# Eight-layer transformer kernel on one Trainium2 core: the int8 attention loop in periods of four units

## The diff under test

The loop steps by periods of four units in place of single units. In a period TensorE does the weighted values of the period before, a first small task, two transpositions, the scores of the next period, two more transpositions, and a second small task. VectorE does four maxima, small tasks, its copies, then what it takes of small tasks; ScalarE does four exponents, its copies, then small tasks. VectorE copies the first unit of each period, and the second too in two periods of four; ScalarE copies the rest. `probs` has four buffers instead of three. The normalisation of the rows for batches 1 to 3 and the addition of `bo` move from VectorE to GpSimd, the latter straight onto the residual. The scores wait for the queries of their own row tile only.

```diff
-SUM_AT = TB * H2 + 12
-
-
 def misc_steps():
 
-    U = TB * H2
-    tasks = {}
+    G = TB * H2 // HG
+    first, second = {}, {}
     for b in range(B):
         if b + 1 < B:
-            for at, kind, a in ((0, "k", 0), (6, "k", 1), (14, "x", 0), (16, "q", 0),
-                                (18, "v", 0), (22, "turn", 0), (28, "turn", 1), (30, "v", 1)):
-                tasks[b * U + at] = (kind, b + 1, a)
+            for p, kind, a in ((0, "v", 0), (2, "v", 1), (4, "q", 0)):
+                first[b * G + p] = (kind, b + 1, a)
+            for p, kind, a in ((0, "k", 0), (1, "k", 1), (3, "x", 0), (5, "turn", 0), (7, "turn", 1)):
+                second[b * G + p] = (kind, b + 1, a)
         for j in range(TB):
-            for at, kind in ((20, "o"), (24, "back"), (26, "y")):
-                tasks[b * U + j * H2 + at] = (kind, b, j)
-    tasks[SUM_AT] = ("sum", 1, 0)
-    return tasks
+            p = b * G + (j + 1) * G // TB
+            first[p + 1] = ("o", b, j)
+            second[p + 2] = ("back", b, j)
+            first[p + 3] = ("y", b, j)
+    first[G + 6] = ("sum", 1, 0)
+    return first, second
...
-        VECTOR_AT = {13: 0, 16: 5, 17: 6, 18: 7, 19: 8, 20: 9, 24: 10, 25: 11}
+        VECTOR_AT = {5: (0,), 6: (5, 6), 7: (7, 8, 9), 8: (10, 11)}
...
+        def by_vector(u):
+            return u % HG == 0 or u % HG == 1 and u // HG % 4 >= 2
+
+        def copies(u):
+
+            n = sum(by_vector(i) for i in range(u + 1))
+            return u + 1 - n, n
...
             def rows(b, j):
                 t = b * TB + j
-                link(nc.vector.tensor_scalar(xn[:, j, :], resid[:, t, :], mv[:, t, 0:1], rstd[:, t:t + 1], ALU.subtract, ALU.mult))
+                if b:
+                    dve.wait_ge(xn_ready, t - TB + 1)
+                else:
+                    link(nc.vector.tensor_scalar(xn[:, j, :], resid[:, t, :], mv[:, t, 0:1], rstd[:, t:t + 1], ALU.subtract, ALU.mult))
                 row_scales(xn[:, j], row["xmax"][:, t:t + 1], row["xs"][:, t:t + 1], row["xinv"][:, t:t + 1], xinv_ready)
...
+            def add_rows(t):
                 dve.wait_ge(y_taken, t + 1)
-                link(nc.vector.tensor_tensor(y[:], y[:], bo[:], ALU.add))
-                dve.wait_ge(dve_chain, chain[0])
+                dve.wait_ge(bo_added, t + 1)
                 nc.vector.tensor_tensor(resid[:, t, :], y[:], resid[:, t, :], ALU.add).then_inc(y_added, 1)
+
+            def moments(t):
                 dve.wait_ge(y_added, t + 1)
...
-            for s in range(UT + 12):
-                b, at = s // U, s % U
-                kind, tb, a = tasks.get(s - 1, (None, 0, 0))
-                if s < UT:
-                    maximum(s)
-                if s >= 2 and s % 2 and s - 2 < UT:
-                    take_probs(s - 2)
+            for p in range(PERIODS + 6):
+                b, at = p // G, p % G
+                if p < PERIODS:
+                    for u in range(p * HG, (p + 1) * HG):
+                        maximum(u)
+                for late, step in ((1, add_rows), (2, moments)):
+                    kind, tb, a = first.get(p - late, (None, 0, 0))
+                    if kind == "y":
+                        step(tb * TB + a)
+                if b + 1 < B:
+                    if at in (0, 1):
+                        rows(b + 1, at)
+                    if at in (2, 3):
+                        clip_rows(b + 1, at - 2)
+                kind, tb, a = second.get(p, (None, 0, 0))
+                if kind == "back":
+                    clip_output(tb * TB + a)
+                if p < PERIODS:
+                    for u in range(p * HG, (p + 1) * HG):
+                        if by_vector(u):
+                            take_probs(u)
+                kind, tb, a = first.get(p, (None, 0, 0))
                 if kind == "v":
                     take_values(tb, a)
                 if kind == "q":
@@ -2096,18 +2126,11 @@
                     add_output(tb, a)
                 if kind == "sum":
                     ahead.mean(dve, sums)
-                if 0 < b < B and at in VECTOR_AT:
-                    if at == 13:
-                        dve.wait_ge(moments_ready, b * TB)
-                    ahead.row_vector(dve, b - 1, VECTOR_AT[at])
-                if b + 1 < B:
-                    if at in (8, 9):
-                        rows(b + 1, at - 8)
-                    if at in (10, 12):
-                        clip_rows(b + 1, (at - 10) // 2)
-                if tasks.get(s + 1, (None,))[0] == "back":
-                    _, tb, a = tasks[s + 1]
-                    clip_output(tb * TB + a)
+                for pair in range(B - 1):
+                    for k in VECTOR_AT.get(p - (pair + 1) * G, ()):
+                        if k == 0:
+                            dve.wait_ge(moments_ready, (pair + 1) * TB)
+                        ahead.row_vector(dve, pair, k)
...
+            def rows(b):
+                for j in range(TB):
+                    t = b * TB + j
+                    if t == TB:
+                        pool.wait_ge(ln_ready, 1)
+                    pool.wait_ge(x16_ready, t - TB + 1)
+                    nc.gpsimd.tensor_scalar(xn[:, j, :], resid[:, t, :], mv[:, t, 0:1], rstd[:, t:t + 1], ALU.subtract, ALU.mult).then_inc(xn_ready, 1)
+
+            def add_bo(b):
+                for j in range(TB):
+                    t = b * TB + j
+                    if b:
+                        pool.wait_ge(xn_ready, t - TB + 1)
+                    else:
+                        pool.wait_ge(x16_ready, t + 1)
+                    nc.gpsimd.tensor_tensor(resid[:, t, :], resid[:, t, :], bo[:], ALU.add).then_inc(bo_added, 1)
+
             half = 9 * PIECES // 2
-            for b in range(3):
-                add_biases(b)
-            ahead.row_gpsimd(pool, 0)
-            quantise(0, half, 54)
-            add_biases(3)
-            ahead.row_gpsimd(pool, 1)
-            quantise(half, 2 * half, 88)
-            ahead.row_gpsimd(pool, 2)
+            add_biases(0)
+            pool.wait_ge(w_loaded, w_count)
+            rows(1)
+            for b in range(B):
+                add_bo(b)
+                if b + 1 < B:
+                    add_biases(b + 1)
+                if b + 2 < B:
+                    rows(b + 2)
+                if b:
+                    ahead.row_gpsimd(pool, b - 1)
+                if b == 1:
+                    quantise(0, half, 60)
+                if b == 2:
+                    quantise(half, 2 * half, 94)
...
-                if u >= 3:
-                    act.wait_ge(probsT_psum, u - 2)
-                nc.scalar.activation(probs[:, u % 3], masked[:, u % 4], ACT.Exp, bias=negmax[:, u:u + 1], scale=-1.0).then_inc(probs_ready, 1)
+                if u >= 4:
+                    act.wait_ge(probsT_psum, u - 3)
+                nc.scalar.activation(probs[:, u % 4], masked[:, u % 4], ACT.Exp, bias=negmax[:, u:u + 1], scale=-1.0).then_inc(probs_ready, 1)
...
-            for s in range(UT + 12):
-                b, at = s // U, s % U
-                kind, tb, a = tasks.get(s - 1, (None, 0, 0))
-                if s < UT:
-                    exponent(s)
-                if s >= 2 and s % 2 == 0 and s - 2 < UT:
-                    take_probs(s - 2)
-                if s % 3 == 0 and 2 <= s // 3 < 2 + 3 * PIECES:
-                    ahead.size(act, s // 3 - 2)
-                if 0 < b < B and at == 14:
+            for p in range(PERIODS + 4):
+                b, at = p // G, p % G
+                if p < PERIODS:
+                    for u in range(p * HG, (p + 1) * HG):
+                        exponent(u)
+                if p and p % NG == 0 and p <= PERIODS:
+                    take_heads(p // NG - 1)
+                if p < PERIODS:
+                    for u in range(p * HG, (p + 1) * HG):
+                        if not by_vector(u):
+                            take_probs(u)
+                kind, tb, a = first.get(p, (None, 0, 0))
+                if kind == "o":
+                    round_output(tb * TB + a)
+                if b + 1 < B and at in (1, 2):
+                    round_rows(b + 1, at - 1)
+                if 1 <= p <= 3 * PIECES:
+                    ahead.size(act, p - 1)
+                if at == 5 and 0 < b < B:
                     ahead.row_scalar(act, b - 1, 0)
+                kind, tb, a = second.get(p, (None, 0, 0))
                 if kind == "k":
                     take_keys(tb, a)
                 if kind == "x":
@@ -2226,14 +2283,6 @@
                     take_turn(tb, a)
                 if kind == "back":
                     take_back(tb * TB + a)
-                if b + 1 < B and at in (9, 10):
-                    round_rows(b + 1, at - 9)
-                if tasks.get(s + 1, (None,))[0] == "o":
-                    _, tb, a = tasks[s + 1]
-                    take_heads(tb * TB + a)
-                if tasks.get(s + 2, (None,))[0] == "back":
-                    _, tb, a = tasks[s + 2]
```

(80 more changed lines are left out.)

## The computation

```python
x = x + _L2_xattn_ref(_layernorm(x, axis=-1), ctx_2048, mask_BxSxS2_ff0, ...)   # x (4, 256, 256), ctx (4, 512, 256)

def _dyn_quant(x):
    s = jnp.maximum(jnp.max(jnp.abs(x), axis=-1, keepdims=True) / 127.0, EPS)
    return jnp.clip(jnp.round(x / s), -127.0, 127.0), s

def _w8a8_linear(x, w, b):
    qx, sx = _dyn_quant(x)
    qw, sw = _quant_weight(w)
    return jnp.einsum('bnc,oc->bno', qx, qw) * (sx * sw[:, 0]) + b

q = _w8a8_linear(x, wq, bq).reshape(B, N, H, D).transpose(0, 2, 1, 3)      # H = 16, D = 16
k = (cond @ wk.T + bk).reshape(B, L, H, D).transpose(0, 2, 1, 3)
v = (cond @ wv.T + bv).reshape(B, L, H, D).transpose(0, 2, 1, 3)
scores = jnp.einsum('bhnd,bhld->bhnl', q, k) * inv_sqrt_d + mask[:, None]
attn = jax.nn.softmax(scores, axis=-1)
o = jnp.einsum('bhnl,bhld->bhnd', attn, v).transpose(0, 2, 1, 3).reshape(B, N, C)
return _w8a8_linear(o, wo, bo)
```

## Where the time went without the edit

| what | before |
|---|---|
| median of 3 runs | 1931.81 us |
| profiled execution, its own time | 1924.42 us |
| span of the profiled execution | 1922.3 us |
| mean granted TensorE clock | 0.976 |
| busy in the span: PE, DVE, ACT, POOL | 1754.0, 1143.4, 979.6, 346.7 us |
| first to last exponent of this loop start at | 967.2 and 1174.7 us |

### Its profile

One profiled execution on the slowest core, in us unless ns is written; L12 is line 12 of the kernel. 1 busy time (PEld: TensorE's weight loads), 2 busy tenths in 40 slices (PEclk: granted clock), 3 DMA queues, 4 the chain that ended last, 5 costly groups with the idle time before them and its releaser, 6 DMA issues. The chain is left out here.

```text
span 1922.3 us, 28607 instructions
## 1 busy us (share of the span) xinstructions
PE 1754.0 (91%) x9993; PEld 1195.8 (62%) x10004; DVE 1143.4 (59%) x2651; ACT 979.6 (51%) x1895; POOL 346.7 (18%) x356
## 2 busy tenths in 40 slices
PE   5899999999999999998688886589999999998998
PEld 3455556875885786686445554456757667576555
DVE  4533247657766665776767786866565565654432
ACT  2211147757656656655666665446566475563110
POOL 1032213004024022211100440820020110200212
PEclk9899999999999999999899998899999999998999
DMA  6044120000000000002200001240000000000210
GB/s 255 12 148 141 36 78 1 1 1 11 1 1 12 1 1 1 1 1 88 90 1 13 2 1 73 94 124 1 1 12 1 11 1 1 1 1 1 75 36 33
DMA packets 21772, 65.60 MB, mean 34 GB/s; under 512 B 2960, under 2 KB 6000, under 8 KB 19200
## 3 DMA queue, kind: packets, MB, share of 16 engines
q1 hardware_dynamic: 21632, 63.79, 9.5%
HBM read 62.43 MB, written 1.34 MB: 33 GB/s over the span
## 5 line engine op out<-in xcount | busy, mean ns | idle before, releaser
L847 PE MATMUL l1x_ps_o<-l1x_probsT,l1x_v 128*128 128x128 f32 x1408 | 178.0, 275 | 0.0
L847 PEld LDWEIGHTS l1x_ps_o<-l1x_probsT,l1x_v 128*128 128x128 f32 x1408 | 167.4, 192 | 1.4 <-issue 1.4
L731 ACT ACTIVATE l1x_probs<-l1x_ps_s,l1x_small 128x640 f32<-128x640 f32 (+1 forms) x128 | 119.9, 937 | 84.4 <-DVE l1x_small L554 83.3
L722 ACT ACTIVATE l1x_probs<-l1x_probs,l1x_small 128x640 f32<-128x640 f32 (+1 forms) x128 | 112.9, 882 | 78.7 <-DVE l1x_small L574 78.4
L552 DVE TENSOR_REDUCE l1x_small<-l1x_ps_s 128x1 f32<-128x640 f32 (+1 forms) x128 | 113.7, 889 | 61.1 <-PE l1x_ps_s L822 60.9
L847 PE MATMUL l3x_ps_o<-l3x_probsT,l3x_v 128*128 128x128 f32 x1024 | 135.6, 275 | 0.0
L819 PE MATMUL l1x_ps_s<-l1x_kT,l1x_qT 128*128 128x512 f32 x256 | 133.0, 601 | 0.2
L819 PE MATMUL l3x_ps_s<-l3x_kT,l3x_qT 128*128 128x512 f32 x256 | 131.0, 593 | 0.0
L722 ACT ACTIVATE l3x_probs<-l3x_probs,l3x_small 128x512 f32<-128x512 f32 x128 | 92.5, 723 | 73.8 <-DVE l3x_small L574 73.8
L2169 ACT ACTIVATE l2x_probs<-l2x_masked,l2x_negmax 128x512 f32<-128x512 f32 x128 | 92.0, 721 | 66.4 <-DVE l2x_negmax L2011 66.1
L847 PEld LDWEIGHTS l3x_ps_o<-l3x_probsT,l3x_v 128*128 128x128 f32 x1024 | 124.6, 192 | 1.9 <-issue 1.4
(11 more groups left out here) (410 smaller groups left out, 3552.2 us busy)
## 6 DMA issues: line engine op xcount, KB each, us to landing
l0f_gate<-l0f_gate_rows SPq DMA_DIRECT2D x32, 256.0 KB
weights<-in_ctxT SPq DMA_DIRECT2D x10, 512.0 KB, 4.1
weights<-in_l0f_d SPq DMA_DIRECT2D x1, 2176.0 KB, 23.6
weights<-in_l0f_g SPq DMA_DIRECT2D x1, 2112.0 KB, 15.4
weights<-in_l0f_u SPq DMA_DIRECT2D x1, 2112.0 KB, 19.9
l0x_ctxT<-in_ctxT SPq DMA_DIRECT2D x4, 512.0 KB, 9.0
l0x_ctx<-in_ctx SPq DMA_DIRECT2D x4, 512.0 KB, 9.7
weights<-in_l1x_wq SPq DMA_DIRECT2D x1, 2048.0 KB, 7.9
```

Source lines behind the costliest of these rows:

```text
L722: nc.scalar.activation(value, value, ACT.Copy, scale=rinv[:, u:u + 1]).then_inc(shares_ready, 1)
L731: nc.scalar.activation(probs[:, x % 3, 0:keys(j)], src, ACT.Exp, bias=negmax[:, u:u + 1], scale=query_rs(u) if rope else -1.0, accum_out=r ...
L847: last = nc.tensor.matmul(ps_o[:, h, :], v[:, k, g * HD:(g + 1) * HD], probsT[:, u % 2, k, :], start=(k == 0), stop=(k == n - 1))
```

## A guess before measuring

No engine was taken as full; engines waiting in turn bound the int8 attention loop. TensorE's 168.8 + 27 - 8 + 4 = 192 us against 208, 16 less, so 1931.8 - 16 = 1916 us, between 1903 and 1930.

## Measured

Faster: a run takes 1.4% less time than it did.

The changed kernel takes 1903.66 us, the median of 4 runs (1901.8 to 1904.97), against 1931.72 us before (4 runs, 1926.17 to 1933.2). The ratio is 0.9862, with a 95% interval of 0.9845 to 0.9878: 28 us faster. The profiled execution took 1904.97 us, with a span of 1903.2 us and a mean granted clock of 0.975.

What follows compares the result with a forecast made beforehand.

Steps and rivals of the forecast that it cites:

- main mechanism: int8 attention loop: the order counts, as engines wait in turn and none is full; 16 us less than 208.
- Four maxima run together, so that the exponents no longer wait for them: VectorE in the attention loop: four maxima right after their scores spare exponents waiting one by one; that wait was 66.1 us.
- The scores are issued between two pairs of transpositions: TensorE's order in each period of the attention loop: claimed as part of the order that counts, without its own size.
- In the old order a small task put between exponents and copies delays all three engines: Old attention loop, exponents and copies alternating: a small task between them delays TensorE, VectorE and ScalarE; no separate size.
- The moved work is not on the path: Bias addition and normalisation to GpSimd, about 5 us of VectorE off the path; 9 us of copies to ScalarE, then about 151.
- What stays is one wait in each period, 0.85 us, 27 us in all, of which the small tasks fill 8: Attention loop, last transposition over ScalarE's last copy to weighted values: 0.57 us and two handoffs; 23 second-place tasks fill perhaps 8.
- Small tasks of ScalarE ahead of the exponents cost about 4 us: ScalarE in the attention loop: small tasks now standing before the exponents give back about 4 us of the gain.
- TensorE's 168.8 busy us: TensorE's busy time in the 208 us attention loop at full clock, the sum's base; the change takes no product away.
- The 35.7 us that the transpositions waited: Old attention loop: transpositions' wait on TensorE, read as waiting for the copy that frees their bank, 35.7 us.
- The way to the other side: Three copies in two of four periods, small tasks behind, make ScalarE late: 0.7 us per period, 22 us more, 1938 us; slower 0.06.

## Afterwards

### Why the prediction was right

The forecast was faster, 1916 us with 1903 to 1930; measured were 1903.66 us. Direction and main mechanism held. The gain was forecast as 16 us and was 28, 12 us more, so that the time lies at the very edge of the range. That it lies inside is in part luck: one of the four runs, 1901.8 us, is below it.

**The main cause.** The fixed order of the period makes the kernel faster. With the order alone, all other parts undone (only the wait of the scores for their own row tile was kept, which the order needs), the kernel took 1903.1 us, as fast as with the whole change (1903.7 us); with all the other parts and the old order it took 1938.4 us, against 1929.0 us of the kernel before. In the loop the exponents' wait for maxima fell from 66.1 to 2.2 us and TensorE's idle time from 39 to 19 us.

**Four maxima run together, so that the exponents no longer wait for them: right, and it carries more than was said.** With VectorE's copies put back between its maxima the kernel took 1936.2 us, and TensorE's scores waited 29.8 us for the fourth maximum. VectorE's run of maxima thus releases the scores as much as the exponents, and without it nothing of the gain is left.

**The scores are issued between two pairs of transpositions: right, for a reason that the prediction didn't give.** With the scores after all four, the kernel took 1918.8 us, 15 us more. There the third transposition waits 18.1 us for its bank to be emptied; in the changed kernel the scores run in that time. The scores in turn fill the 13.9 us that the weighted values wait in the changed kernel, so that TensorE is idle only 5.5 us more; the other 10.4 us of the longer loop are in its busy sum (the time in which the trace has a product on TensorE), of which the transpositions, cut into shorter stretches, explain about 5.

**In the old order a small task put between exponents and copies delays all three engines: not shown.** No run moved the small tasks alone. Their new places don't give the gain by themselves, since the kernel with VectorE's copies back between its maxima has them and took 1936.2 us.

**The moved work is not on the path: right.** VectorE's 5 us of normalisation and bias addition, put back with an even share of the copies and three buffers, changed the time by 0.5 us. That ScalarE has room for the copies it takes over held too: it is busy 148.0 us of the loop, where 151 were forecast.

**What stays is one wait in each period, 0.85 us, 27 us in all, of which the small tasks fill 8: the size of the single wait was too large.** It is the wait of the weighted values for ScalarE's last copy. In the nine periods in which no small task stands before it, it was 0.68 to 0.73 us. Over 31 periods that would be 22 us (an estimate from these nine), and 13.9 us were measured, in 25 periods, so the small tasks filled 8 us as forecast. The term came out at 14 us, not 19.

**Small tasks of ScalarE ahead of the exponents cost about 4 us: right.** The transpositions wait 3.8 us for exponents in the loop, in seven periods, and each time ScalarE was at small tasks before these exponents. With 1.4 us of smaller gaps TensorE's idle time is 19 us, where 23 were forecast.

**TensorE's 168.8 busy us were taken as a constant, and they aren't one.** At full clock much the same products were busy for 168.3 us before (1906 recorded), 165.3 us in the changed kernel (1919) and 175.7 us with the scores last (1921), while the weight loads stayed at 109.4, 109.7 and 109.2 us. This busy sum, in which the ends of the products are modelled, shifts with how densely they follow one another: eight transpositions in one go stand with 1.09 us, two stretches of four with 1.26 us together. Here the shift is 3 us of the missing gain. The Trainium skill, "Perfetto Trace Analysis", section Identifying the Most-Contended Engine, says that matmul busy time is no good measure of how near TensorE is to its limit, as pipelined matmuls look smaller in the trace, and names the busy share of the weight loads as one that is better. This trace fits it: the weight loads are busy for 59% of the loop (109.7 of 184.4 us) and the products for 90%, and it was the products' sum that moved.

**A reading.** The 35.7 us that the transpositions waited in the kernel before were taken as all for copies. 32.2 us were, and 3.4 us were for exponents; no term of the sum hangs on it.

**The rest of the difference.** The loop gave 23.1 us and its two ends 1.4 us, so 24.5 us up to the next layer. The spans of the two profiled executions differ by less, 19.1 us, since that of the changed kernel lost 3.3 us before this attention began (947.1 before, 950.4 now) and 2.2 us in the next layer, both in code that the change doesn't touch. Of the 3.3 us, 2.8 stand in one stretch of an earlier layer, before and in the changed kernel (window, length, busy time of PE, weight loads, DVE, ACT and POOL, granted clock, DMA share, GB/s):

```profile
262.60:278.20 15.60, 15.49 (x48) 7.73 (x49) 8.29 (x24) 11.12 (x24) 0.00 (x0) 1.00 0.54 207
```

```profile
263.20:281.60 18.40, 18.34 (x48) 8.81 (x49) 8.29 (x24) 11.10 (x24) 0.00 (x0) 0.84 0.46 176
```

The products are the same, the granted clock was 1.00 and then 0.84. The medians differ by 28 us; the profiled execution of the kernel before, with 1924.4 us, was 7 us faster than its median. So 24.5 of the 28 us are located, and the last few lie within the spread of the kernel before, whose runs went from 1924.0 to 1935.9 us. No run here explains them further.

**The way to the other side** was that ScalarE becomes the late engine. It did not: ScalarE is idle in the loop for 36 us of 184, and waits 33.5 us for transpositions. But this path is close by: with ScalarE's copies and exponents alternating again, so that the period's small tasks and exponents of the next stand ahead of the last two copies, the weighted values waited 83.4 us and the kernel took 1987.5 us, 84 us more than the changed kernel.

### What to carry to other kernels

Where three engines hand tiles to each other in turn and none is full, look for the in-order queue whose head waits while ready work stands behind it: here a copy put back ahead of a maximum cost 1 us in each of 31 periods, and putting all maxima first gave it back without less work. Let each engine first do what another engine waits for soonest: the maxima, which release the next scores and exponents, before the copies on VectorE, and the copies, which release the weighted values, before small tasks and the next period's exponents on ScalarE (the other way round cost 84 us). Put long independent products on TensorE where its banks are being emptied. Taking work off an engine that leads brought nothing here: 15 us of VectorE's busy time, more or less, moved the time by 0.5 us.

### What the runs showed of the hardware

The granted clock in the same stretch of the same program differed from one execution to another. The first 19.2 us of the next layer in the kernel before, then in the changed kernel, then in the kernel with the order alone (columns as above):

```profile
1188.80:1208.00 19.20, 17.26 (x105) 11.66 (x108) 8.89 (x20) 11.97 (x21) 7.00 (x11) 0.89 0.83 329
```

```profile
1167.60:1186.80 19.20, 17.51 (x93) 11.68 (x96) 7.26 (x17) 10.74 (x18) 5.41 (x9) 0.76 0.84 329
```

```profile
1168.20:1187.40 19.20, 17.26 (x105) 11.65 (x108) 8.88 (x20) 11.97 (x21) 7.00 (x11) 0.91 0.84 327
```

The program is the same there, but the mean granted clock was 0.89 and then 0.76, a longer part of the stretch at the lower of the two levels (1.2 and 2.4 GHz), and in the same time 93 and not 105 products were recorded. The layer's first phase took 40.3 us (1167.6 to 1207.9) where it had taken 38.5 us (1188.8 to 1227.3): most of the 2.2 us that the next layer gave back. All three follow some 14 us of a nearly idle TensorE at the end of the attention. With the order alone it was 0.91, so the new order by itself did not lower it there. These are one execution each, so what of it is the change's and what is chance stays open.

With the copies of ScalarE alternating and TensorE waiting 2.7 us in each period, the mean granted clock inside the loop was 0.90, where the other kernels had 0.98 to 1.00.
